# One decoder layer on one core: first and fifth turn reordered, x scale on GpSimd, o tiles quantised on ScalarE

## The diff under test

- Groups 2 to 4: the four steps from the x maximum to the x scale go from VectorE to GpSimd, with a power of -1 for the reciprocal. TensorE's broadcast of the maximum now waits for the scale (xq_s).
- The o tiles of groups 0 and 1 are quantised by ScalarE (Identity with bias and scale) instead of VectorE, after its share of the conversion of W_O in turn 1.
- Prologue and turn 1: x of group 1 is quantised and the slots are ordered ahead of the weights; half of the computation of the rows' places stands ahead of the first factor's DMA; the second expert's c_hi comes later.
- Turn 4: slot 0 is transposed into bank_q, ahead of the last residual of the first three groups; slot 1 is transposed, and its halves are made, later in the turn; the o tiles are transposed and projected back earlier.
- The DMAs of factors 6 and 7 are issued later in turn 4, and f_hi and f_lo are made later in turn 5.

The diff, cut to its core:

```diff
         g_c = sb("g_c", [P, 1])
+        x_rq = sb("x_rq", [P, GT])
+        half_magic = sb("half_magic", [P, 1])
         n1_sum, n1_mean, n1_dev, n1_v, n1_d, n1_b = (
...
-        XCH, GCH = 2, 3
+        GCH = 3
+
+        def on_gpsimd(g):
+
+            return 2 <= g <= MERGE + 1
+
+        def x_links(g):
+
+            return sum(5 if on_gpsimd(i) else 2 for i in range(g + 1))
...
                 pool.memset(pad_row[:, D:ROW].bitcast(I32), NO_TOKEN).then_inc(s.pad, 1)
+                pool.memset(half_magic[:], HALF_MAGIC).then_inc(s.half_magic, 1)
                 pool.wait_ge(s.fixed, 5)
...
                     link(pool.tensor_tensor(x_r[:, i, :], x_ve[:], minus_half[:], ALU.pow), s.xch)
+                    if not on_gpsimd(g):
+                        return
+                    pool.wait_ge(s.mxx, GT * g + GT)
+                    pool.wait_ge(s.qx, GT * (g - 1))
+                    pool.wait_ge(s.mcb, g - 1)
+                    link(pool.tensor_tensor(x_mr[:], x_max[:, i, :], x_r[:, i, :], ALU.mult), s.xch)
+                    link(pool.tensor_scalar(x_mc[:, i, :], x_mr[:], GUARD, None, ALU.max), s.xch)
+                    link(pool.tensor_tensor(x_rc[:, i, :], x_mc[:, i, :], minus_one[:], ALU.pow), s.xch)
+                    pool.tensor_tensor(x_rq[:], x_rc[:, i, :], x_r[:, i, :], ALU.mult).then_inc(s.x_rq, 1)
+                    pool.wait_ge(s.x_rq, g - 1)
+                    pool.tensor_scalar(x_q[:, i, :], x_rq[:], QMAX, None, ALU.mult).then_inc(s.xq_s, 1)
...
-                def places():
+                def places(late):
                     now = slot_at[:, 0:N_TILES, :].rearrange(et)
                     later = slot_at[:, 1:, :].rearrange(et)
+                    if late:
+                        link(pool.tensor_tensor(shift[:], shift[:], over[:], ALU.mult), s.route)
+                        link(pool.tensor_scalar(placed[:], now, float(P), None, ALU.mult), s.route)
+                        link(pool.tensor_tensor(placed[:], placed[:], pos[:], ALU.add), s.route)
+                        link(pool.tensor_tensor(placed[:], placed[:], shift[:], ALU.add), s.route)
+                        link(pool.tensor_tensor(placed[:], placed[:], chosen[:], ALU.mult), s.route)
+                        link(pool.tensor_tensor(placed[:, 0:2, :], placed[:, 0:2, :], placed[:, 2:4, :], ALU.add), s.route)
+                        link(pool.tensor_tensor(place_f[:], placed[:, 0, :], placed[:, 1, :], ALU.add), s.route)
+                        pool.tensor_copy(place[:], place_f[:]).then_inc(s.place, 1)
+                        return
                     pool.wait_ge(s.next_fill, 6)
...
                     link(pool.tensor_scalar(shift[:], shift[:], float(P), -float(P), ALU.mult, ALU.add), s.route)
-                    link(pool.tensor_tensor(shift[:], shift[:], over[:], ALU.mult), s.route)
-                    link(pool.tensor_scalar(placed[:], now, float(P), None, ALU.mult), s.route)
-                    link(pool.tensor_tensor(placed[:], placed[:], pos[:], ALU.add), s.route)
-                    link(pool.tensor_tensor(placed[:], placed[:], shift[:], ALU.add), s.route)
-                    link(pool.tensor_tensor(placed[:], placed[:], chosen[:], ALU.mult), s.route)
-                    link(pool.tensor_tensor(placed[:, 0:2, :], placed[:, 0:2, :], placed[:, 2:4, :], ALU.add), s.route)
-                    link(pool.tensor_tensor(place_f[:], placed[:, 0, :], placed[:, 1, :], ALU.add), s.route)
-                    pool.tensor_copy(place[:], place_f[:]).then_inc(s.place, 1)
...
                 fill_events()
+                number_slots()
                 weight_ready(W_F)
-                number_slots()
                 open_slots()
...
                 weight_ready(W_G)
+                places(late=False)
                 add_factor(1)
-                places()
+                places(late=True)
+                power_x(2)
                 scale_g(0)
-                power_x(2)
...
                 token_of_row(0)
-                add_factor(6)
...
                     power_2(n - 1)
+                    token_of_row(n)
                     if turn == MERGE + 1:
-                        add_factor(7)
-                    token_of_row(n)
+                        add_factor(6)
                     if is_group(g):
...
                     scatter_rows(p)
+                    if turn == MERGE + 1:
+                        add_factor(7)
                     if is_group(g + 2):
...
                     act.wait_ge(s_xg[g], 16)
-                    after(act, s.xch, XCH * g)
+                    after(act, s.xch, x_links(g - 1))
                     a.activation(squares[:, 0, j, :], x_tile(g, j), ACT.Square, accum_out=x_ss[:, g % 2, j:j + 1]).then_inc(s.sqx, 1)
...
                                  accum_out=o_ms[:, p % 2, j:j + 1]).then_inc(s.sqo, 1)
+
+                def quantise_o(p):
+                    act.wait_ge(s.oq_s, p + 1)
+                    act.wait_ge(s.mxo, GT * p + GT)
+                    act.wait_ge(s.half_magic, 1)
+                    for j in range(GT):
+                        tile = o_tok[:, p % 2, j, :]
+                        a.activation(tile, tile, ACT.Identity, bias=half_magic[:], scale=o_q[:, j:j + 1]).then_inc(s.qo, 1)
...
                 def high_a(n):
-                    high(n, bank_a if n > TAIL - 1 else bank_tr, a_hi, s.ta, s.z, s.tah)
+                    high(n, bank_a if n > TAIL - 1 else bank_tr if n else bank_q, a_hi, s.ta, s.z, s.tah)
...
                 tanh_f(0, 0)
-                tanh_f(0, 1)
                 weight_sum(W_O)
                 weight_ready(W_G)
+                tanh_f(0, 1)
                 forget(0, 0)
...
                         weight_ready(W_O)
-                        high_of_ctx(1, range(KC))
+                    if turn < MERGE:
+                        quantise_o(p)
                     silu_h(g, 0)
...
                     silu_h(g, 1)
+                    if turn == 1:
+                        high_of_ctx(1, range(KC))
                     square_x(g + 2, 0)
...
+                high_a(0)
                 square_1(MERGE - 1)
-                high_a(0)
                 norm_1(MERGE - 1)
...
                     silu_z(n - 1)
-                    if turn == MERGE + 2:
-                        high_of_factors()
                     square_o(p, 0)
...
                         forget(g, 1)
-                    high_a(n)
+                    if turn > MERGE + 1:
+                        high_a(n)
                     square_2(n - 1)
...
                         max_row(g + 1)
+                    if turn == MERGE + 2:
+                        high_of_factors()
                     norm_2(n - 1)
...
                         high_m(n - 2)
+                    if turn == MERGE + 1:
+                        high_a(n)
                     if is_group(g):
...
                         square_3(n - 3)
+                    if turn == MERGE + 1:
+                        o_by_channel(p)
                     silu_z(n)
-                    o_by_channel(p)
+                    if turn > MERGE + 1:
+                        o_by_channel(p)
                     if is_group(g + 2):
...
                     i = g % 2
-                    dve.wait_ge(s.xch, XCH * (g + 1))
+                    nth = g + 1 if g < 2 else g - MERGE + 1
+                    dve.wait_ge(s.xch, x_links(g))
                     dve.wait_ge(s.mxx, GT * g + GT)
                     v.tensor_tensor(x_mr[:], x_max[:, i, :], x_r[:, i, :], ALU.mult).then_inc(s.x_mr, 1)
-                    dve.wait_ge(s.x_mr, g + 1)
+                    dve.wait_ge(s.x_mr, nth)
                     after(dve, s.mcb, g - 1)
...
                     v.tensor_scalar(x_mc[:, i, :], x_mr[:], GUARD, None, ALU.max).then_inc(s.x_mc, 1)
-                    dve.wait_ge(s.x_mc, g + 1)
+                    dve.wait_ge(s.x_mc, nth)
                     v.reciprocal(x_rc[:, i, :], x_mc[:, i, :]).then_inc(s.x_rc, 1)
-                    dve.wait_ge(s.x_rc, g + 1)
+                    dve.wait_ge(s.x_rc, nth)
                     v.scalar_tensor_tensor(x_q[:, i, :], x_rc[:, i, :], QMAX, x_r[:, i, :], ALU.mult, ALU.mult).then_inc(s.xq_s, 1)
...
                 def low_a(n):
-                    low(n, bank_a if n > TAIL - 1 else bank_tr, a_hi, a_lo, s.tah, s.z, s.tal)
+                    low(n, bank_a if n > TAIL - 1 else bank_tr if n else bank_q, a_hi, a_lo, s.tah, s.z, s.tal)
...
                 scale_x(1)
+                quantise_x(1)
+                order_slots()
                 weight_scale(W_F)
                 round_weights(W_F)
-                order_slots()
                 weight_scale(W_I)
...
                 rescale_f(0, 0)
-                quantise_x(1)
-                rescale_f(0, 1)
                 weight_scale(W_G)
                 round_weights(W_G)
+                rescale_f(0, 1)
                 rescale_i(0, 0)
...
                     max_o(p, 1)
-                    scale_x(g + 1)
```

(52 more changed lines are left out.)

## The program it belongs to

```python
x = layernorm(x + attn(x, Wi, Wf, Wg, Wo, g_norm_weight))
x = layernorm(x + experts(x, token_ids, ctx))
x = layernorm(x + (einsum('btd,rde->bte', x, factors) / sqrt(8) + bias))

def bitlinear(x, w):                    # attn: every product goes through this
    xn = rmsnorm(x)
    s = 127 / clip(max(abs(xn), axis=-1), 1e-5)
    xq = clip(round(xn * s), -128, 127) / s
    ws = 1 / clip(mean(abs(w)), 1e-5)
    wq = clip(round(w * ws), -1, 1) / ws
    return xq @ wq.T

def attn(x, ...):
    f = sigmoid(bitlinear(x, Wf))
    i = silu(bitlinear(x, Wi)) * (1 - f)
    h = scan(f, i)                      # h[t] = f[t] h[t-1] + i[t], along the 512 tokens of a row
    o = rmsnorm(bitlinear(x, Wg)) * g_norm_weight * (h * sigmoid(h))
    return bitlinear(o, Wo)

def experts(h, token_ids, ctx):         # expert e = token_id // 6250
    g = silu(h @ ctx[e].T);  u = h @ ctx[e].T
    return (g * u) @ ctx[e]             # of the token's own expert
```

## Where the time went without the edit

| | before |
|---|---|
| time of the profiled execution | 374.65 us |
| its span | 372.9 us |
| busy: PE, VectorE, ScalarE, GpSimd | 292.1, 225.8, 231.0, 200.0 us |
| turns 1 to 3, 33.3 to 92.95 us: busy VectorE / PE | 57.68 of 59.65 us / 35.68 us |
| granted clock of TensorE in 40 to 60, 60 to 80, 80 to 100 us | 0.66, 0.74, 0.69 |
| from 200 to 372.9 us: PE busy, granted clock | 146.95 of 172.9 us, 0.93 |

### Profiler output for the unedited kernel

How to read it: one execution, slowest core, us unless ns; L and a number is a source line. 1 busy time by engine, 2 the same in 40 slices (tenths; PEclk the granted TensorE clock), 3 DMA queues, 4 the chain that set the end, 5 groups by cost and what they waited for, 6 DMA issues and landing times.

```text
span 372.9 us, 5740 instructions
## 1 busy us (share of the span) xinstructions
PE 292.1 (78%) x1518; PEld 218.7 (59%) x1518; DVE 225.8 (61%) x488; ACT 231.0 (62%) x456; POOL 200.0 (54%) x381
## 2 busy tenths in 40 slices
PE   1467275765878997997999995999299999999960
PEld 1345152442655775674877674776288888888640
DVE  4899999999177589757656854352234444444320
ACT  4889759695458787765767666256145555555531
POOL 2646867858545457375555846546044444444442
PEclk9998669596698999998999998799799999999985
DMA  8999977824883330021003102201301111100000
GB/s 269 391 387 362 217 134 166 161 78 108 205 168 56 61 114 2 29 84 59 0 30 110 34 28 85 58 28 56 115 28 57 58 54 40 52 28 24 29 7 0
DMA packets 17406, 37.02 MB, mean 99 GB/s; under 512 B 1503, under 2 KB 1631, under 8 KB 17376
## 3 DMA queue, kind: packets, MB, share of 16 engines
q0 software_dynamic: 6496, 15.74, 18.1%
q1 hardware_dynamic: 10880, 20.92, 16.7%
HBM read 26.68 MB, written 10.76 MB: 100 GB/s over the span
## 4 chain that ended last, share of the span: by engine, by line
PE 37%; POOL 6%; issue 5%; DMA 5%; ACT 4%; DVE 3%; POOLq 0%; ACTq 0%; DVEq 0%; SPq 0%
PE bank_m L1264 4%; PE bank_m L1265 4%; PE bank_m L1268 4%; PE bank_z L1264 3%; DMA sorted_rows<-r,place 3%; PE bank_z L1265 3%; PE bank_z L1268 3%; PE bank_y L1264 3%; PE bank_y L1265 3%; PE bank_y L1268 3%; DMA rows<-sorted_rows 2%; PE bank_tr L1235 2%; POOL n_d L313 2%; PE bank_q L1235 2%; POOL x L353 1%
## 5 line engine op out<-in xcount | busy, mean ns | idle before, releaser
L312 POOL TENSOR_SCALAR n_v<-n_dev 128x1 f32<-128x1 f32 (+1 forms) x46 | 10.1, 220 | 65.9 <-ACT x L626 30.0
L1264 PE MATMUL bank_m<-f_hi,m_hi 128*128 128x512 f32 x76 | 32.7, 430 | 3.3 <-DVE f_lo L876 2.5
L1264 PE MATMUL bank_y<-c_hi,h_hi 128*128 x76 | 32.7, 430 | 2.8 <-ACT h_hi L594 1.6
L1264 PE MATMUL bank_z<-c_hi,a_hi 128*128 x76 | 32.9, 433 | 2.4 <-ACT a_hi L594 2.4
L895 DVE TENSOR_TENSOR act_z<-bank_z,act_z 128x512 f32<-128x512 f32 x19 | 13.1, 691 | 34.7 <-ACT act_z L608 34.7
L358 POOL DMA_INDIRECT out<-r,token_of x19 | 20.6, 1087 | 22.8 <-ACT r L633 19.5
L1265 PE MATMUL bank_z<-c_lo,a_hi 128*128 x76 | 31.8, 419 | 0.0
L1265 PE MATMUL bank_y<-c_lo,h_hi 128*128 x76 | 31.0, 408 | 0.0
L1265 PE MATMUL bank_m<-f_lo,m_hi 128*128 128x512 f32 x76 | 30.9, 406 | 0.0
L313 POOL TENSOR_TENSOR n_d<-n_v,minus_half 128x1 f32<-128x1 f32 (+1 forms) x46 | 28.3, 615 | 3.8
L353 POOL TENSOR_TENSOR x<-x,bias_b 128x512 f32<-128x512 f32 x19 | 24.9, 1313 | 9.7 <-PE bank_q L1235 9.5
(11 more groups left out here) (205 smaller groups left out, 863.5 us busy)
## 6 DMA issues: line engine op xcount, KB each, us to landing
f_sum<-in_factors POOLq DMA_DIRECT2D x7, 1024.0 KB, 9.5
rows<-sorted_rows SPq DMA_DIRECT2D x19, 256.5 KB, 3.0
xs<-in_x SPq DMA_DIRECT2D x8, 512.0 KB, 5.8
c_stage<-in_ctx_t SPq DMA_DIRECT2D x4, 1024.0 KB, 14.7
sorted_rows<-pad_row SPq DMA_DIRECT2D x1, 1539.0 KB, 22.2
w_stage<-in_wf_t SPq DMA_DIRECT2D x1, 1024.0 KB, 7.5
w_stage<-in_wi_t SPq DMA_DIRECT2D x1, 1024.0 KB, 9.6
w_stage<-in_wg_t SPq DMA_DIRECT2D x1, 1024.0 KB, 11.8
```

The lines of the kernel that those rows point to most:

```text
L1264: t.matmul(bank[:], hi[:, c, :], w_hi(c), start=(c == 0), stop=False)
```

## Measured

The edit cost 3.2% of the run time.

The changed kernel takes 385.28 us (median of 10 runs, 380.29 to 387.87) against 373.59 us (10 runs of the kernel before, 369.63 to 378.12): a ratio of 1.0325, 95% interval 1.0265 to 1.0385, about 12 us slower. I had forecast 5.5 us faster.

A forecast was written before the change was run, and what follows sets the result against it. VectorE was taken to bound the first three turns, with TensorE nearly always busy from there on. Gains of 3.5 + 3 + 1.5 less 2.5 us gave 5.5 us, so 364.8 us, between 360.5 and 369.0.

The forecast's parts named there:

- VectorE sheds 3.5 us in turns 1 to 3: Turns 1 to 3: 1.6 us from quantising o tiles, 1.4 us from the x scale, 0.5 us from quantising x of group 1.
- The crossing to turn 4 gives 3 us: Crossing to turn 4: TensorE's waits for r (2.0 us) and a_hi (1.6 us) nearly go; 3 us net.
- slot 0's rows: At the crossing to turn 4: these rows may be late by 0.5 us, already counted in the 3 us net.
- Slot 1's rows arrive sooner, net 1.5 us: Turn 4: 2.8 us wait for rows shrinks with factor 6 later; 1.5 us counted, as slot 1's a_hi moves behind norm and silu.
- the 8.9 us of the prediction: Time of a load of rows beside factor 6, against a median of 3.2 us; blamed for the 2.8 us wait.
- f_lo behind gates and scans costs 2.5 us: Turn 5, before the mix: f_lo moves behind two gates and four scans, some 3.5 us together; 2.5 us lost.
- The factors' DMAs: Turn 4: factor 6 starting later eases the load of rows; factors 6 and 7 issued some 7 us later.
- The strongest slower case: Factors 6 and 7 reach f_sum late, ScalarE blocks, first mix over 10 us late: 375 us; over 2% slower given chance 0.05.

## Review

### Why the prediction was wrong

The main cause of the loss is the place of factor 7's DMA. Factors 6 and 7 are the last two of the seven 1 MB DMAs that GpSimd issues to add up f_sum. The change issues factor 7 right behind the scatter of group 3, by when TensorE is in turn 5, so 1 MB of accumulating traffic runs beside the load of the rows of slot 3, on which all engines come to wait: the load took 6.8 us instead of 2.9, TensorE waited 5.54 us for it instead of 0.19, and f_lo came after that. With this one DMA moved ahead of the scatter, into idle time of GpSimd, the ratio to the kernel before fell from 1.0325 to 1.0066, and turn 5 took 17.5 us to the first mix (the factor product of slot 0) instead of 22.4. The second cause is the late f_hi and f_lo, the halves of f_sum that the first mix needs: alone on the kernel before they cost 1.1% and took turn 5 from 14.1 to 17.3 us. So of the 8.2 us that the changed kernel loses there, some 5 go to factor 7 and some 3 to the late halves.

That these two parts hold the whole loss is shown: late factors and late halves alone, on the kernel before, gave 1.0248 (1.0168 to 1.0329), and the changed kernel with both put back ran at 1.0021 (0.9961 to 1.0082). How they share the timed loss is less sure, since they don't add up: with factors 6 and 7 both put back and only the halves late the changed kernel still ran at 1.0248, although its turn 5 took 17.5 us too.

Step by step, by the prediction's own terms. In the two traces the changed kernel is 2.3 us ahead at the start of turn 4, loses that in turn 4, loses 8.2 us in turn 5 up to the first mix, and wins 1.8 us from there to the end.

- *VectorE sheds 3.5 us in turns 1 to 3.* Wrong in size. From the first rescale of turn 1 to the end of turn 3 VectorE took 58.7 us instead of 59.7: 1.0 us (57.8 to 59.7 us in five traces with the new order, 59.2 to 59.7 in three with the old). VectorE lost its work, but GpSimd came later with it. It now does the whole x scale first, and so the g scale and the start of the o scale fall beside VectorE's rounding of W_O. Timeline of GpSimd in turn 1 of the changed kernel, start us, us, instruction:

```profile
41.33 1.09 POOL L292 TENSOR_TENSOR g_k<-g_k 128x2 f32<-128x2 f32 x1
...
47.82 0.20 POOL L306 TENSOR_TENSOR o_q<-o_rc,o_r 128x2 f32<-128x2 f32 x1
...
49.77 0.19 POOL L292 TENSOR_TENSOR g_k<-g_k 128x2 f32<-128x2 f32 x1
```

  The same 128x2 product takes 1.09 us beside VectorE's rounding and 0.19 us later. The Trainium skill, GPSIMD Engine Reference, section Specifications, says that GpSimd shares its SBUF interfaces with VectorE and contends with instructions of VectorE in a two-port mode or with two SBUF inputs; the trace agrees in that the product slowed from 0.19 to 1.09 us beside VectorE's work, but it doesn't show in which mode the rounding ran. So the scale of o was ready at 48.0 us instead of 44.0, TensorE waited 7.2 us for the rounded o tiles instead of 5.4, and VectorE, which had been the bound, waited for TensorE at the end of turn 1 and the start of turn 2 (0.51, 0.80 and 0.43 us). Turn 1 began 1.1 us later as well. The first weights landed 9.5 us after their issue instead of 7.5; in the other traces, of either order, it was 7.6 to 9.5 us, so this differs from one execution to the next.
- *The crossing to turn 4 gives 3 us.* Right but for the size: from the mean of the last residual to the start of turn 4 it took 5.1 us instead of 7.5, 2.4 us less. That hangs on when slot 0's rows land, which I had priced at 0.5 us: over the five traces with the new order it was 2.8 to 5.1 us in four, and 9.7 us in the one in which TensorE waited 5.01 us for these rows.
- *Slot 1's rows arrive sooner, net 1.5 us.* The mechanism was right, the sign of the net wrong. With factor 6 late the rows came in 2.6 us instead of 8.0 (the 8.9 us of the prediction was the load behind it, of slot 2), and in the kernel before with only the factors and the halves late, turn 4 was 2.35 us shorter. But the new order of turn 4 puts slot 1's a_hi behind a norm, and TensorE, idle for 1.72 and then 2.50 us, went on at a lower clock. The first product of slot 1 (up) by windows, the changed kernel and then the kernel before (length; busy us and instructions of TensorE, its weight loads, VectorE, ScalarE and GpSimd; granted clock, DMA share, GB/s):

```profile
113.50:118.80 5.30, 5.23 (x13) 3.90 (x14) 1.84 (x3) 1.35 (x2) 1.20 (x7) 0.52 0.82 122
```

```profile
115.80:118.70 2.90, 2.90 (x16) 2.19 (x13) 2.78 (x5) 2.90 (x7) 2.67 (x8) 1.00 0.15 20
```

  The same products took 5.2 us at a granted clock of 0.52 (near the lower level, 1.2 GHz) and 2.9 us at 1.00. Turn 4 grew by 2.4 us in all, and turn 5 began at 129.46 us against 129.37: everything won up to the crossing had been given back.
- *f_lo behind gates and scans costs 2.5 us.* Right in the mechanism, somewhat low: with this alone on the kernel before, turn 5 took 3.2 us more to the first mix and the timed runs some 4 us more.
- *The factors' DMAs.* This is the step that failed. I had read that a load of rows took 8.9 us beside factor 6, and counted the later factor 6 as a gain, but put the contention of the later factor 7 with another load at nothing, without a reason. It stood in the diff: issued right after the scatter whose rows are loaded next. It cost a wait of 5.54 us, and 4.8 us of turn 5.
- *The strongest slower case*, 375 us, named the late factors and a first mix over 10 us late. The factors were issued 12.0 and 16.8 us later, not some 7, and the mix was 8.3 us late, but not as I said: in the changed kernel ScalarE came to f_hi at 148.4 us, 4.9 us after factor 7 had landed. ScalarE blocks on the factor only if f_hi is made early: the changed kernel with f_hi and f_lo put back ran at 1.0431, with TensorE waiting 13.3 us.

What stays open: the traces of one execution each show 6.5 of some 12 us. And no trace tells why the changed kernel with factors 6 and 7 put back ran at 1.0248, when moving factor 7 alone gave 1.0066 and putting the halves back as well gave 1.0021. Its one trace has a wait of 5.01 us for slot 0's rows, which the trace with the halves put back has not; but the two kernels issue the same work up to there, and whether its other runs had this wait wasn't seen.

### What to carry to other kernels

When a DMA is moved, look up which transfer will be in flight beside it, and who waits for that one: here a background transfer of 1 MB behind a scatter whose rows are loaded next made TensorE wait 5.54 us, and with the same transfer 13 us earlier, ahead of the scatter, the load landed in 2.9 us and the wait was 1.14 us. A wait that is read as contention in one place is a price for every other place where the same two transfers can meet. Work taken off the bounding engine brings little if the engine that gets it does it later than it is needed: 1.0 us of an expected 3.5 here. And one trace of each kernel isn't enough for a difference of a few us: the start of turn 4 moved by up to 6.6 us between kernels whose work up to there was nearly the same.

### What the runs showed of the hardware

A load of 256.5 KB from HBM landed 2.6 to 3.1 us after its issue when no factor was in flight. Issued 2.6 us or more after a factor that was still in flight it took 6.8 to 9.1 us, though SyncE issues the load and GpSimd the factor, and it came in about when the factor did. In the changed kernel the load of slot 3's rows landed at 142.7 us, factor 7 at 143.5 us, and the next load, issued 0.5 us behind the first, at 143.9 us. In four more traces the first such load landed 1.1 to 1.7 us before the factor, and the second 0.2 to 0.3 us after it. So the wait to reckon with was here nearly all that was left of the big transfer. The Trainium skill, DMA: Bandwidth & Descriptors, section Queues, rings and completion order, says that each DMA engine goes round robin between the queue rows that it has work for. By that the load would share the engines with the factor; the trace agrees in that the load came in ahead of the factor, issued earlier, but by 0.8 us only; the DMA share was 1.10 and then 1.03 from 137 to 143 us.

A load issued sooner behind a factor suffered less. Over the eight traces the load of slot 0's rows landed in 3.0 to 3.2 us when issued 0.76 to 0.86 us after factor 5, in 3.4 to 4.4 us after 0.99 to 1.09 us, and in 5.6 us after 1.26 us: small shifts in the time of issue moved it by up to 2.6 us.
